# Filler products between the phases of a graph layer, statistics from PSUM, and a new order of the first gathers

## What was changed

Four things. (1) In the first turn of the gathers the four tiles of the dst side come first, then those of the src side; before, the sides took turns. (2) The last turn's statistics are counted from the products in PSUM and not from their copy in SBUF; the copy adds the bias and the PSUM values lack it, so the bias is taken from the other parts' means and put back in the final mean. ScalarE makes the copies after the batch norm's root. (3) TensorE runs products whose results nobody reads (`stay_busy`, 128 columns each): 3 and 2 around the transposes of the last turn, 2 ahead of the last turn's product, 7 ahead of the head's transposes. (4) Each of the head's two tiles has a value instruction and a count of the semaphore of its own; the first needs no running sum, and the messages of the head lie in SBUF in place of PSUM.

```diff
+                if t.is_number(0):
+                    for tile in range(G):
+                        gather(tile, 0)
+                    pool.wait_ge(src_loaded, IDX_LOADED)
+                    for tile in range(G):
+                        gather(tile, 1)
+                else:
+                    for tile in range(G):
+                        for side in range(2):
+                            gather(tile, side)
...
-                if t.is_number(0):
-                    pool.wait_ge(head_value, 1)
-                else:
+                if not t.is_number(0):
                     wait_turn(pool, value_ready, t)
...
                 for tile in range(G):
+                    if t.is_number(0) and tile < HEAD:
+                        pool.wait_ge(head_value, tile + 1)
...
+            def stay_busy(bank, times):
+                for _ in range(times):
+                    nc.tensor.matmul(bank[:, FIRST:G * P], ident[:], ident[:], start=True, stop=True)
+
             wait_turn(pe, ends_copied, last.back(2))
             wait_turn(pe, y_kept, last.back(2))
+            wait_turn(pe, h_ready, last.back(2))
+            stay_busy(centred_ps[b], 3)
             pe.wait_ge(gathered[last.j], last.count(16 * 2 * G) - 2 * 16)
...
             turn_tile.then_inc(turned, 1)
-            wait_turn(pe, h_ready, last.back(2))
+            stay_busy(centred_ps[b], 2)
             wait_turn(pe, ends_copied, last)
...
+            wait_turn(pe, ln_ready, last)
+            stay_busy(var_ps, 2)
             wait_turn(pe, h_ready, last)
             nc.tensor.matmul(first_pre_ps[:, first], wt_nodes[:], ends_h[:, b, first], start=False, stop=True).then_inc(
...
                     turn_kept(t)
+                    stay_busy(var_ps, 7)
                     pe.wait_ge(head_affine, 1)
...
-            V.tensor_copy(last_stats[:, 1, 1::3], early[:, 0:1].to_broadcast([P, 2]))
+            V.tensor_scalar(last_stats[:, 1, 1::3], early[:, 0:1].to_broadcast([P, 2]), bias[:], None, ALU.subtract)
...
-            V.bn_stats(last_stats[:, 3, :], pre[:, late.at(G * P):late.at(G * P) + G * P]).then_inc(counted, 1)
+            linked(V.bn_stats(last_stats[:, 3, :], pre[:, late.at(G * P):late.at(G * P) + G * P]))
+            V.tensor_scalar(last_stats[:, 3, 1::3], last_stats[:, 3, 1::3], bias[:], None, ALU.subtract).then_inc(counted, 1)
...
-            wait_turn(dve, pre_copied, last)
-            last_pre = last.at(G * P)
-            V.bn_stats(last_stats[:, 0, :], pre[:, last_pre:last_pre + FIRST]).then_inc(counted, 1)
-            dve.wait_ge(end_pre, 1)
-            linked(V.bn_stats(last_stats[:, 2, :], pre[:, last_pre + FIRST:last_pre + FIRST + LONG]))
+            wait_turn(dve, multiplied, last)
+            V.bn_stats(last_stats[:, 0, :], first_pre_ps[:, first]).then_inc(counted, 1)
+            dve.wait_ge(end_multiplied, 1)
+            linked(V.bn_stats(last_stats[:, 2, :], end_pre_ps[:, 0:LONG]))
...
-            V.tensor_scalar(neg_mean, moments[:, 0:1], -1.0, None, ALU.mult)
+            V.tensor_scalar(neg_mean, moments[:, 0:1], bias[:], -1.0, ALU.add, ALU.mult)
...
+            head_values(0, head_part[:, 0])
             for tile in range(HEAD):
...
+            for tile in range(1, HEAD):
+                dve.wait_ge(run_step, tile + 1)
+                head_values(tile, run[:, 0, tile, :])
```

More of the change, by code:

```diff
@@ L503, in gathers, with gather @@
                     pool.sem_inc(waited, 1)
-                for tile in range(G):
+                def gather(tile, side):
                     landed = end_gathered if t.is_number(TURNS - 1) and tile == G - 1 else gathered[t.j]
[L506 to L515, removed]
+                    at = t.j * G + tile
+                    rows = LONG if landed is end_gathered else P
+                    index = idx[:, side, at:at + 1] if early else gather_idx[0:rows, t.j, side, tile:tile + 1]
+                    pool.indirect_dma_start(
+                        out=ends[0:rows, t.j, tile, side, :], out_offset=None, in_=x,
+                        in_offset=bass.IndirectOffsetOnAxis(ap=index, axis=0),
+                    ).then_inc(landed, 16)
+                if t.is_number(0):
[8 more added lines that the diff above has]
+                            gather(tile, side)
             run_turns(pool, gathers, TURNS, TURNS)
@@ L715, in _ @@
             nc.scalar.activation(ends_rstd[:, b, end], ends_ln[:, end], ACT.Exp, scale=-0.5).then_inc(end_rstd, 1)
-            wait_turn(act, multiplied, last)
-            last_pre = last.at(G * P)
[L718 to L722, removed]
             act.wait_ge(bn_var, 1)
@@ L727, in _ @@
             nc.scalar.activation(bn_root, bn[:, 0:1], ACT.Exp, scale=-0.5).then_inc(bn_rstd, 1)
+            last_pre = last.at(G * P)
+            nc.scalar.activation(pre[:, last_pre:last_pre + FIRST], first_pre_ps[:, first], ACT.Identity, bias=bias[:],
+                                 scale=1.0).then_inc(pre_copied, 1)
+            nc.scalar.activation(pre[:, last_pre + FIRST:last_pre + FIRST + LONG], end_pre_ps[:, 0:LONG], ACT.Identity,
+                                 bias=bias[:], scale=1.0).then_inc(end_pre, 1)
             def keep_runs(t):
@@ L1214, in _ @@
             head = slice(0, HEAD)
+            wait_turn(dve, pre_copied, last)
+            dve.wait_ge(end_pre, 1)
             dve.wait_ge(head_log, 1)
@@ L1219, in _, with head_values @@
             dve.wait_ge(head_signal, 1)
-            V.tensor_tensor(msg[:, head], signal[:, head], gate[:, 0, head], ALU.mult).then_inc(head_msg, 1)
+            head_part = ends[:, 1, 0]
+            V.tensor_tensor(head_part, signal[:, head], gate[:, 0, head], ALU.mult).then_inc(head_msg, 1)
+            head_kept = kept_ps[0][:, 0:HEAD * D].rearrange("p (t d) -> p t d", t=HEAD)
+            def head_values(tile, sums):
+                V.scalar_tensor_tensor(value[:, 0, tile], sums, is_sorted[:], head_kept[:, tile], ALU.mult,
+                                       ALU.add).then_inc(head_value, 1)
             dve.wait_ge(goes_staged, 1)
+            dve.wait_ge(keep_turned, 1)
             dve.wait_ge(head_msg, 1)
+            head_values(0, head_part[:, 0])
             for tile in range(HEAD):
@@ L1226, in _ @@
                 before = run[:, 0, tile - 1, :] if tile else run[:, RING - 1, G - 1, :]
-                V.scalar_tensor_tensor(run[:, 0, tile, :], before, goes_now[:, 0, tile:tile + 1], msg[:, tile],
+                V.scalar_tensor_tensor(run[:, 0, tile, :], before, goes_now[:, 0, tile:tile + 1], head_part[:, tile],
                                        ALU.mult, ALU.add).then_inc(run_step, 1)
[L1229 to L1233, removed]
+            for tile in range(1, HEAD):
+                dve.wait_ge(run_step, tile + 1)
+                head_values(tile, run[:, 0, tile, :])
             def messages(t):
```

## The program it belongs to

```python
h = relu(layernorm(x))                                 # x: 100000 x 64 float32
z = concat([h[dst], h[src], edge_attr], axis=1)        # 25000 edges, dst sorted, 64 columns each
signal = softplus(batchnorm(z @ W_core.T + b_core))    # mean and variance over all the edges
gate = sigmoid(batchnorm(z @ W_filter.T + b_filter))
out = x + h + segment_sum(gate * signal, dst)
```

## Where the time went without the edit

| | before |
| --- | --- |
| median of 3 runs | 770.02 us (770.0 to 770.25) |
| profiled execution | 770.87 us, span 769.1 us |
| GpSimd (POOL) busy | 564.5 us, 73% |
| VectorE (DVE) busy | 563.7 us, 73% |
| ScalarE (ACT) busy | 387.7 us, 50% |
| TensorE (PE) busy | 376.0 us, 49% |
| mean granted TensorE clock | 0.722 of full speed |

### Profiler output for the unedited kernel

How to read it: one execution, slowest core, us unless ns; L and a number is a source line. 1 busy time by engine, 2 the same in 40 slices (tenths; PEclk the granted TensorE clock), 3 DMA queues, 4 the chain that set the end, 5 groups by cost and what they waited for, 6 DMA issues and landing times. The chain is left out here.

```text
span 769.1 us, 8715 instructions
## 1 busy us (share of the span) xinstructions
PE 376.0 (49%) x1190; PEld 224.9 (29%) x1190; DVE 563.7 (73%) x1206; ACT 387.7 (50%) x885; POOL 564.5 (73%) x610
## 2 busy tenths in 40 slices
PE   1465556666555455555566655755333333333310
PEld 0233333333333233333333332433222222222200
DVE  2889888999989899998899997576455445554540
ACT  1445455544544444454555445478655665556610
POOL 6777777777777777777777777537777777777774
PEclk9887887888988888878878889955555555555555
DMA  6155555555545555555555544312111111111000
GB/s 174 40 168 170 171 169 169 166 164 167 170 140 166 155 157 169 170 169 170 170 168 164 168 141 111 94 43 67 48 51 53 53 53 47 54 53 53 28 23 13
DMA packets 48907, 89.94 MB, mean 117 GB/s; under 512 B 14803, under 2 KB 22021, under 8 KB 48895
## 3 DMA queue, kind: packets, MB, share of 16 engines
q1 hardware_dynamic: 29736, 70.59, 28.6%
q0 software_dynamic: 18960, 19.10, 11.4%
q10 hardware_dynamic: 199, 0.13, 0.1%
HBM read 51.52 MB, written 38.41 MB: 117 GB/s over the span
## 5 line engine op out<-in xcount | busy, mean ns | idle before, releaser
L512 POOL DMA_INDIRECT ends<-in_x,gather_idx x360 | 339.6, 943 | 109.7 <-issue 109.7
L558 POOL DMA_INDIRECT out<-edge,scatter_idx x156 | 151.2, 969 | 62.4 <-issue 35.4
L823 PE MATMUL turned_ps<-ident,ends 128*128 128x128 f32 x192 | 41.1, 353 | 191.6 <-DMA ends<-in_x,gather_idx 177.9
L664 ACT ACTIVATE node_ln<-node_var,eps 128x17 f32<-128x17 f32 x46 | 14.3, 310 | 158.7 <-DVE node_var L1066 158.7
L823 PEld LDWEIGHTS turned_ps<-ident,ends 128*128 128x128 f32 x192 | 26.8, 176 | 202.1 <-issue 151.2
L1100 DVE SCALAR_TENSOR_TENSOR row_ps<-node_y,row_ps 128x448 f32<-128x448 f32 x138 | 74.5, 540 | 12.2
L840 PE MATMUL var_ps<-ends_sq,mean_of 128*128 128x512 f32 x96 | 77.0, 898 | 1.0 <-ACT ends_sq L656 1.0
L1109 DVE TENSOR_TENSOR node_y<-row_ps,nodes 128x448 f32<-128x448 f32 x138 | 73.5, 532 | 3.2
L939 PE MATMUL turned_ps<-ident,ends_t 128*128 128x128 f32 x194 | 53.9, 434 | 44.3 <-ACT ends_t L740 39.4
L845 PE MATMUL pre_ps<-edge_t,wt_edge 128*128 128x256 f32 x192 | 74.5, 530 | 0.8 <-ACT pre L641 0.8
L1245 DVE COPY scatter_idx<-run_idx 128x4 int32 (+1 forms) x48 | 8.2, 171 | 89.4 <-DMA out<-edge,scatter_idx 89.4
(11 more groups left out here) (183 smaller groups left out, 791.0 us busy)
## 6 DMA issues: line engine op xcount, KB each, us to landing
nodes<-in_x SPq DMA_DIRECT2D x45, 544.0 KB
out<-node_y SPq DMA_DIRECT2D x45, 544.0 KB, 3.1
y_keep<-keep_t SPq DMA_DIRECT2D x48, 128.0 KB, 2.3
nodes<-y_keep SPq DMA_DIRECT2D x48, 128.0 KB, 2.6
ends<-in_x,gather_idx POOLq DMA_INDIRECT x360, 2.3
edge<-in_edge_attr SPq DMA_DIRECT2D x48, 88.0 KB
out<-edge,scatter_idx POOLq DMA_INDIRECT x195, 2.2
edge<-in_edge_attr SPq DMA_DIRECT2D x49, 40.0 KB
```

The source lines that it names most:

```text
L512: pool.indirect_dma_start(out=ends[0:rows, t.j, tile, side, :], out_offset=None, in_=x, in_offset=bass.IndirectOffsetOnAxis(ap=index, axis=0),
L558: pool.indirect_dma_start(out=out, out_offset=index, in_=value[:, t.j, tile, :], in_offset=None).then_inc(scattered[t.j], 16)
L823: last = nc.tensor.transpose(turned_ps[b][:, tile * P:(tile + 1) * P], ends[:, t.j, tile].rearrange("p s d -> p (s d)"), ident[:])
```

## Timing with the edit

The edit hardly moved the run time (-0.41%).

| | before | after |
| --- | --- | --- |
| median | 770.01 us (769.47 to 770.25, 6 runs) | 766.83 us (766.12 to 768.05, 6 runs) |
| profiled execution | 770.87 us, span 769.1 us | 768.05 us, span 766.3 us |
| mean granted TensorE clock | 0.722 | 0.724 |

The ratio is 0.9959, with a 95% interval of 0.9946 to 0.9972: 3.2 us faster, between 2.2 and 4.2. The profiled execution of after is the slowest of its six. Its six lie 1.93 us apart.

The account below looks back on a forecast made before the run. GpSimd's indirect DMAs set the time except where it idles, at the start and between the phases. Gains of 1.5 + 1.05 + 0.5 + 0.25 + 0.6 + 0.2 = 4.1 us gave 766.0 us, range 764.9 to 768.0.

Parts of the forecast that it names:

- The start: First phase's start: four dst gathers first cut GpSimd's 1.81 us wait for src indices to 0.30, gaining 1.5 us.
- Passed on through gathers that never wait for anything else: First phase: the 1.5 us gained at the start carries through the later gathers, which wait only for issue.
- The fillers hold the clock: Between the phases: filler products keep TensorE's granted clock at 1.00, where it fell to 0.50 at 495 to 498 and from 501 us.
- 1.05 + 0.5 + 0.25: Filler gains between the phases: L911 and L915 start 1.05 us sooner, L926 saves 0.5, the head's transposes 0.25.
- the term of 1.05 us: Last turn: L905 takes 0.91 us for 1.62, L859 1.1 for 1.9; L911 and L915 start about 1.05 us sooner.
- Statistics from PSUM: Between the phases: reading statistics from PSUM takes ScalarE's 0.58 us copy out, gaining 0.6 us.
- the head by tile: Second phase's start: values by tile start the first scatter 0.8 us sooner; turn 1 leaves about 0.2 us.
- The rival: Between the phases: half-speed fillers delay critical products, losing 1.8 us and costing about 1.5 more: 769.2 us; no separate chance given.

## Afterwards

### Why the prediction was right, and where a step missed

Forecast were 766.0 us, a range of 764.9 to 768.0, and faster with a chance of 0.93. Measured were 766.83 us against 770.01, ratio 0.9959 (0.9946 to 0.9972). Direction and range held; the gain was 3.2 us for 4.1. That the sum came out so near is luck in part: taking the fillers out cost 0.5 us where they had been given 1.8, and taking the new order out cost 2.1 us where it had been given 1.5.

The main cause of the gain is that GpSimd no longer stands idle at the start. It sets the pace of both phases, with 390 gathers that wait for nothing but issue. With four dst gathers put first, its wait of 1.81 us for the src indices became the usual 0.3, and the last gather was issued 1.48 us sooner (491.91 us for 493.39). With this order put alone into the old kernel the time fell by 1.36 us (768.76 for 770.12); with the old order put back into the changed kernel it rose by about 2.1 us, to 769.02 (1.10 us under the old kernel of the same chip, for 3.18). Alone it gives more than the new statistics and the head together (0.90 us), and taken out it costs more than the fillers do (0.5 us). The order, the statistics and the head without any filler gave 2.76 us, 0.5 more than the 1.36 and 0.90 of the parts alone; where that comes from is open.

Point by point:

- **The start, 1.5 us: right.** 1.36 us alone. Why it is worth 2.1 us on top of the rest is not settled. The wait that it removes was 1.78 to 2.38 us from execution to execution, so 0.6 us may be of that.
- **"Passed on through gathers that never wait for anything else": incomplete.** The gathers do run on so, but the transposes of the last turn, number 48, also wait in TensorE's queue behind turns 46 and 47. In the profiled execution of the change, the granted clock was 0.50 at 475 to 480 us, the products of turn 46 took 1.9 us for 1.0, and the transposes began at 493.98 us, 2.07 us after the last gather's issue; before it was 0.13 us. With 18 more filler products in turn 46's wait it was 0.05 us, the median came to 766.33 us and the spread from 1.93 to 0.48 us. So this stretch may cost 0.5 us of the missing 0.8 us in the median, though the intervals of the two kernels overlap; in the two traced executions turn 1's first scatter came 1.85 us sooner with the added products. The half clock in turn 46 is not the change's work: with the new statistics and head alone, which alter nothing before 491 us, it was 0.50 there from 477 us on, and in the old kernel it was 1.00. How often it falls there in either kernel is not known from one traced execution each.
- **The fillers hold the clock: borne out where it was seen to fall without them, wrong in size.** The forecast gave them 1.05 + 0.5 + 0.25 = 1.8 us. In the profile after, the clock is 1.00 from 494 to 507 us where its mean was 0.65, and the last turn's products take 0.91 us for 1.62 and 1.40. In that execution the clock gave back even more than the term of 1.05 us, whose own durations (1.62 to 0.91 and 1.9 to 1.1) add up to 1.5: from the start of the first 384-column product to that of the second 1.89 us pass for 3.42, which is 1.53 less. But with all fillers taken out of the changed kernel it took 767.36 us, 0.5 us more, and the intervals do not part that from nothing. The sum was made against one execution of the kernel before in which the clock had fallen, as if it fell so in every kernel and execution. Without fillers, products of the same two lines took 0.91 and 0.88 us, and the clock fell only behind them, at 500 to 501 us, where the head's transposes then took 0.69 us for 0.44. TensorE had been kept at work by the late chain up to the first of them. That this is why the clock stayed is not shown: with 18 products in turn 46 and none of the change's own, it stayed at 1.00 after a wait of 0.53 us as well. The Trainium skill says in "TensorE: Matmul & The Clock Gate", Part 1, that the default state is throttled and "activity releases the throttle"; the trace after agrees, as the clock was 0.50 behind the idle 5.64 us in turn 46 and 1.00 again at 481 us, with TensorE at work on real products from 475 us on.
- **Statistics from PSUM, 0.6 us, and the head by tile, 0.2 us of 0.8: borne out in their sum.** The two alone, with neither fillers nor the new order, gave 0.90 us (770.02 for 770.92); neither was run without the other. From the start of the last turn's product to the first statistics 0.95 us pass for 2.05: 0.49 by the clock (0.91 for 1.40), the remaining 0.6 by the copy that left the path. The first scatter moved by 3.17 us and turn 1's by 2.74, with a new wait of 0.74 us for turn 1's values, which were ready only 2.53 us sooner (512.33 us for 514.86): by this working 0.2 us of the head's gain stays.
- **The rival, fillers that do not hold the clock and stand in front at half speed (769.2 us): did not come.** A mild form did: three of them stand ahead of transposes whose gathers have landed, from 493.31 us to the transposes at 493.98 us. The transposes begin 0.51 us behind the end of the product ahead of them, for 0.10 us with no filler, so this costs about 0.4 us.

### What to carry to other kernels

Idle time at the very start of the engine that sets the pace can be worth its full length when that engine waits for nothing later (here 1.36 us by itself, for 1.5 us of idle time); look there first. A gain read from one execution holds for the state of the clock in that execution: before filler products are priced, see in other executions or nearby variants whether the clock falls there at all. When the bounding engine gets faster, follow the in-order queue of the next one back for some turns, as a wait may have stood there that hid a slow stretch.

### What the runs showed of the hardware

- After waits of much the same length in turn 46 the clock was full in one execution and half in two others: 1.00 after 3.98 us (kernel before), 0.50 after 3.99 us (change without fillers) and after 4.01 us (statistics and head alone). Up to there the first two programs differ only in the order of the first eight gathers, and the first and the third not at all.
- More filler is not always less time: 18 products in turn 46 gave nothing that was measured without the 14 between the phases (2.74 us under the kernel before of the same chip, for 2.76 with no filler); with those 14 the kernel was 3.79 us under. The intervals of these runs touch or overlap, so the sizes are rough.
- A scatter whose value comes last starts 0.85 us after that value: 509.87 to 510.72 before, and 506.70 to 507.55 after. Turn 1's first scatter, for which GpSimd had just come free, started 0.78 us after its last value (512.33 to 513.11).
- The pace of the gathers is not quite fixed. With the statistics and the head alone, the first three started within 0.02 us of those of the kernel before (7.72 us for 7.74 in the third), and the last was issued 0.72 us later (494.11 for 493.39).
